# Expert weights gathered in two parts, and three buffers for the normalised rows

### What does this kernel compute?

```python
x = x + _layernorm(attn(_layernorm(x)))        # q, k, v, g, o: five 1024x1024 products
x = x + _layernorm(ffn(_layernorm(x)))
# ffn, on xf of 1024 columns:
combine = (one_hot(idx) * weights[..., None]).sum(1)      # top 2 of 16, from 2 of 4 groups
h = silu(xf @ We1 + be1) * (xf @ We3 + be3)               # per expert, 1024 -> 512
y = sum over experts of combine * (h @ We2 + be2)         # 512 -> 1024
z = silu(xf @ ws1 + bs1) * (xf @ ws3 + bs3) @ ws2 + bs2   # shared, 1024 -> 1024 -> 1024
return y + z
```

### Which lines change?

The cast copies of the weights stand in two DRAM tensors, W1 with W3 (`wx13`) and W2 (`wx2`), and each expert is cast by two transfers. Each tile's buffer is filled by two gathers with a set of semaphores each: W1 with W3 is asked for when up(j) is done, W2 when down(j) is done. A tile's scatter is issued one step later in GpSimd's program. x2 has three buffers, two of them in the space of `combine_fm`; a tile of x is reloaded one tile later than before.

```diff
-    wxbf = nc.dram_tensor("wxbf", [E * 128, WROW], BF16, kind="Internal").ap()
+    wx13 = nc.dram_tensor("wx13", [E * 128, 8 * D], BF16, kind="Internal").ap()
+    wx2 = nc.dram_tensor("wx2", [E * 128, 4 * D], BF16, kind="Internal").ap()
...
+    x2_alt = nc.alloc_sbuf_tensor_at("x2_alt", [128, 2, D], BF16, offset=at(combine_fm))
+    def x2_at(t):
+        return x2_alt[:, t % 3 - 1, :] if t % 3 else x2_bf[:, :]
...
             for t in range(NT):
                 b = (NPT + t) % XR
                 sp.wait_ge(s_x2, t + 1)
-                sp.dma_start(out=x2d_t[:, t, :], in_=x2_bf[:, :]).then_inc(s_x2d, 16)
+                sp.dma_start(out=x2d_t[:, t, :], in_=x2_at(t)).then_inc(s_x2d[t % 3], 16)
                 sp.dma_start(out=xscr_t[:, t, :], in_=xtile[:, b, :]).then_inc(s_spill[b], 16)
-                if t + XR < NT:
-                    sp.wait_ge(s_spill[b], 16 * (t // XR + 1))
-                    sp.dma_start(out=xtile[:, b, :], in_=x_own_t[:, t + XR, :]).then_inc(s_x[b], 16)
+                if 0 < t and t - 1 + XR < NT:
+                    c = (NPT + t - 1) % XR
+                    sp.wait_ge(s_spill[c], 16 * ((t - 1) // XR + 1))
+                    sp.dma_start(out=xtile[:, c, :], in_=x_own_t[:, t - 1 + XR, :]).then_inc(s_x[c], 16)
...
             def expert_cast(e):
-                pool.dma_start(out=wx3[e * 128:(e + 1) * 128, :, :], in_=wexp[e * 128:(e + 1) * 128, :, :]).then_inc(s_xc, 16)
+                rs = slice(e * 128, (e + 1) * 128)
+                pool.dma_start(out=wx13_c[rs, :, :], in_=wexp[rs, 0:8, :]).then_inc(s_xc, 16)
+                pool.dma_start(out=wx2_c[rs, :, :], in_=wexp[rs, 8:12, :]).then_inc(s_xc, 16)
...
-            def weights(j):
+            def up_weights(j):
                 k = tile_at(j)
-                pool.indirect_dma_start(out=wring[j % LANES][:, :], out_offset=None, in_=wxbf[:, :],
+                pool.indirect_dma_start(out=wring[j % LANES][:, 0:8 * D], out_offset=None, in_=wx13[:, :],
                                         in_offset=off(ap=widx[:, k:k + 1], axis=0),
-                                        bounds_check=last_row, oob_is_err=False).then_inc(s_wg[j % LANES], 16)
+                                        bounds_check=last_row, oob_is_err=False).then_inc(s_wg13[j % LANES], 16)
+            def down_weights(j):
...
             for j in range(3):
-                weights(j)
+                up_weights(j)
                 tokens(j)
+                if j > 0:
+                    down_weights(j - 1)
+            down_weights(2)
             pool.wait_ge(s_su3, 32)
-            weights(3)
+            up_weights(3)
+            down_weights(3)
...
             for j in range(NJ):
-                k = tile_at(j)
                 if j + 4 < NJ:
-                    pool.wait_ge(s_y, 2 * (j + 1))
-                    pool.wait_ge(s_wg[j % LANES], 16 * (j // LANES + 1))
-                    weights(j + 4)
+                    pool.wait_ge(s_u3, j + 1)
+                    pool.wait_ge(s_wg13[j % LANES], 16 * (j // LANES + 1))
+                    up_weights(j + 4)
+                if j > 0:
+                    if j + 3 < NJ:
+                        pool.wait_ge(s_y, 2 * j)
+                        pool.wait_ge(s_wg2[(j - 1) % LANES], 16 * ((j - 1) // LANES + 1))
+                        down_weights(j + 3)
+                    scatter(j - 1)
+                    if j + 4 < NJ:
+                        pool.wait_ge(s_xgT, j + 2)
+                        pool.wait_ge(s_xg[(j + 1) % 3], 16 * ((j + 1) // 3 + 1))
+                        tokens(j + 4)
...
             def up(j):
-                pe.wait_ge(s_wg[j % LANES], 16 * (j // LANES + 1))
+                pe.wait_ge(s_wg13[j % LANES], 16 * (j // LANES + 1))
...
             def down(j):
                 w = wring[j % LANES]
+                pe.wait_ge(s_wg2[j % LANES], 16 * (j // LANES + 1))
                 pe.wait_ge(s_hTe, j + 1)
...
                     act.wait_ge(s_nmr3, t)
-                    if t > 1:
-                        act.wait_ge(s_tb, tuse["x", t - 2])
-                        act.wait_ge(s_x2d, 16 * (t - 1))
-                    act.activation(x2_bf[:, :], xtile[:, (NPT + t - 1) % XR, :], AF.Identity,
+                    if t == 2:
+                        act.wait_ge(s_brow, 3)
+                    if t > 3:
+                        act.wait_ge(s_tb, tuse["x", t - 4])
+                        act.wait_ge(s_x2d[(t - 1) % 3], 16 * ((t - 1) // 3))
+                    act.activation(x2_at(t - 1), xtile[:, (NPT + t - 1) % XR, :], AF.Identity,
                                    bias=nmr[:, 6 + (t - 1) % 2, :], scale=rstd[:, 6 + (t - 1) % 2, :]).then_inc(s_x2, 1)
```

More of the change, by code:

```diff
@@ L307, in build_nc @@
         s_ct, s_cev = sem("comb_tr"), sem("combine_ready")
-        s_xc, s_x2d = sem("expert_cast"), sem("x2_stored")
+        s_xc, s_x2d = sem("expert_cast"), tuple(sem(f"x2_stored{i}") for i in range(3))
         s_ws13, s_ws2 = tuple(sem(f"ws13_{i}") for i in range(4)), sem("ws2")
@@ L312, in build_nc @@
         s_hot, s_wix, s_tok = sem("hot_ready"), sem("widx_ready"), sem("tok_ready")
-        s_wg = tuple(sem(f"wgather{i}") for i in range(LANES))
+        s_wg13 = tuple(sem(f"w13gather{i}") for i in range(LANES))
+        s_wg2 = tuple(sem(f"w2gather{i}") for i in range(LANES))
         s_xg = tuple(sem(f"xgather{i}") for i in range(3))
@@ L416, in ln1 @@
                 rsqrt(i % 4, s_nmr)
-            wx3 = wxbf.rearrange("r (c d) -> r c d", d=D)
+            wx13_c, wx2_c = wx13.rearrange("r (c d) -> r c d", d=D), wx2.rearrange("r (c d) -> r c d", d=D)
             def shared_piece(c):
@@ L476, in _ @@
             last_row, last_y = pool.to_reg(E * 128 - 1), pool.to_reg(2 * TCORE - 1)
-            def weights(j):
+            def up_weights(j):
                 k = tile_at(j)
-                pool.indirect_dma_start(out=wring[j % LANES][:, :], out_offset=None, in_=wxbf[:, :],
+                pool.indirect_dma_start(out=wring[j % LANES][:, 0:8 * D], out_offset=None, in_=wx13[:, :],
                                         in_offset=off(ap=widx[:, k:k + 1], axis=0),
-                                        bounds_check=last_row, oob_is_err=False).then_inc(s_wg[j % LANES], 16)
+                                        bounds_check=last_row, oob_is_err=False).then_inc(s_wg13[j % LANES], 16)
+            def down_weights(j):
+                k = tile_at(j)
+                pool.indirect_dma_start(out=wring[j % LANES][:, 8 * D:12 * D], out_offset=None, in_=wx2[:, :],
+                                        in_offset=off(ap=widx[:, k:k + 1], axis=0),
+                                        bounds_check=last_row, oob_is_err=False).then_inc(s_wg2[j % LANES], 16)
             def tokens(j):
@@ L487, in tokens @@
                                         in_offset=off(ap=tokx[:, k:k + 1], axis=0)).then_inc(s_xg[j % 3], 16)
-            pool.wait_ge(s_xc, 16 * E)
-            pool.wait_ge(s_x2d, 16 * NT)
+            pool.wait_ge(s_xc, 32 * E)
+            for k in range(3):
+                pool.wait_ge(s_x2d[k], 16 * len(range(k, NT, 3)))
             for t in range(NT - XR, NT):
@@ L502, in _, with scatter @@
                 tokens(j)
-            for j in range(NJ):
+            def scatter(j):
                 k = tile_at(j)
-                if j + 4 < NJ:
-                    pool.wait_ge(s_y, 2 * (j + 1))
-                    pool.wait_ge(s_wg[j % LANES], 16 * (j // LANES + 1))
-                    weights(j + 4)
                 pool.wait_ge(s_ye0, j + 1)
@@ L515, in _ @@
                                         bounds_check=last_y, oob_is_err=False).then_inc(s_ysc[j % 4], 16)
[L516 to L519, removed]
+            for j in range(NJ):
+                if j + 4 < NJ:
[8 more added lines that the diff above has]
+                    scatter(j - 1)
+                    if j + 4 < NJ:
+                        pool.wait_ge(s_xgT, j + 2)
+                        pool.wait_ge(s_xg[(j + 1) % 3], 16 * ((j + 1) // 3 + 1))
+                        tokens(j + 4)
+            scatter(NJ - 1)
             for t in range(NT):
@@ L659, in _ @@
                     pe.wait_ge(s_x2, t - 1)
-                    to_tbank("x", t - 2, x2_bf)
+                    to_tbank("x", t - 2, x2_at(t - 2))
                 if t > 0:
@@ L685, in _ @@
             pe.wait_ge(s_x2, NT - 1)
-            to_tbank("x", NT - 2, x2_bf)
+            to_tbank("x", NT - 2, x2_at(NT - 2))
             pe.wait_ge(s_tbe, tuse["m", NT - 1])
@@ L716, in _ @@
             pe.wait_ge(s_x2, NT)
-            to_tbank("x", NT - 1, x2_bf)
+            to_tbank("x", NT - 1, x2_at(NT - 1))
             shared_up(2)
@@ L1211, in _ @@
                                           ALU.add))
+            for k in range(1, 3):
+                dve.wait_ge(s_x2d[k], 16 * len(range(k, NT, 3)))
             for k, bank in enumerate((pT, pQT)):
```

### Where does the old version spend its time?

One profiled execution on the slowest core, in us unless ns is written; L12 is line 12 of the kernel. 1 busy time (PEld: TensorE's weight loads), 2 busy tenths in 40 slices (PEclk: granted clock), 3 DMA queues, 4 the chain that ended last, 5 costly groups with the idle time before them and its releaser, 6 DMA issues.

```text
span 1440.5 us, 23116 instructions; the slowest of 8 cores (1389.2 to 1440.5 us)
## 1 busy us (share of the span) xinstructions
PE 1241.1 (86%) x7869; PEld 623.6 (43%) x7869; DVE 847.1 (59%) x1345; ACT 405.5 (28%) x465; POOL 326.1 (23%) x534
## 2 busy tenths in 40 slices
PE   0679999999999998898899958999779988998773
PEld 0335555555554454454454524444335444444221
DVE  0558888888887787687787736622222222222787
ACT  0212222222222334334333412122223332232122
POOL 0201111111111121122212220012344444342223
PEclk9989999999999999999999979999999999999997
DMA  9988898988971774675476497074786578586992
GB/s 188 207 198 110 147 159 145 158 148 150 156 132 15 111 92 99 132 107 100 117 147 110 69 153 132 1 285 192 255 248 234 151 252 304 175 235 206 282 387 119
DMA packets 55728, 238.01 MB, mean 165 GB/s; under 512 B 13487, under 2 KB 22063, under 8 KB 50368
## 3 DMA queue, kind: packets, MB, share of 16 engines
q0 software_dynamic: 29184, 152.93, 54.7%
q1 hardware_dynamic: 24128, 75.22, 15.6%
q10 hardware_dynamic: 2304, 8.39, 1.4%
HBM read 357.15 MB, written 95.94 MB: 315 GB/s over the span
## 4 chain that ended last, share of the span: by engine, by line
PE 51%; DMA 24%; DVE 12%; issue 6%; SPq 4%; ACT 2%; POOL 1%; DVEq 0%; POOLq 0%; ACTq 0%
PE pS L537 12%; DMA wring<-wxbf,widx 10%; DMA x2d<-x_bf 8%; PE pA L537 7%; PE pB L537 7%; PE pS L759 4%; PE pS L705 3%; DMA xtile<-x_pre 3%; DMA ws<-wshr 3%; PE pT L532 3%; PE pA L759 2%; PE pB L759 2%; PE pO L780 2%; PE pKT L780 2%; DVE bnb L943 2%
## 5 line engine op out<-in xcount | busy, mean ns | idle before, releaser
L537 PE MATMUL pS<-wvT,xlnfm 128*128 128x512 bf16 x848 | 193.5, 382 | 0.0
L404 POOL TENSOR_SCALAR ve<-mv 128x1 f32<-128x1 f32 x112 | 37.3, 333 | 651.1 <-DVE mv L946 650.9
L537 PEld LDWEIGHTS pS<-wvT,xlnfm 128*128 128x128 bf16 x848 | 81.3, 98 | 88.8 <-issue 2.4
L480 POOL DMA_INDIRECT wring<-wxbf,widx x47 | 47.3, 1007 | 271.9 <-PE pKT L780 123.7
L537 PE MATMUL pA<-wkT,xlnfm 128*128 128x512 bf16 x424 | 101.8, 384 | 1.4 <-ACT xlnfm L825 1.4
L537 PE MATMUL pB<-wkT,xlnfm 128*128 128x512 bf16 x424 | 100.3, 379 | 0.0
L759 PE MATMUL pS<-wring,XgT 128*128 128x512 bf16 x368 | 89.1, 386 | 0.0
L943 DVE BATCH_NORM_STATS2 bnb<-xtile 128x6 f32<-128x512 f32 x80 | 55.0, 687 | 52.6 <-DMA vdec_sb<-vdec 39.4
L818 ACT ACTIVATE xln_bf<-xtile,nmr,rstd 128x1024 bf16<-128x1024 f32 x64 | 78.7, 1231 | 10.0 <-POOL nmr L409 10.0
L1240 DVE TENSOR_TENSOR htm<-pB,h 128x512 bf16<-128x512 f32 x24 | 16.6, 692 | 103.3 <-PE pB L759 103.3
L1233 DVE COPY Yb<-pKT 128x512 f32<-128x512 f32 x47 | 32.5, 692 | 69.7 <-PE pKT L780 69.7
(11 more groups left out here) (330 smaller groups left out, 2400.2 us busy)
## 6 DMA issues: line engine op xcount, KB each, us to landing
wxbf<-wexp POOLq DMA_DIRECT2D x16, 3072.0 KB, 32.7
xtile<-x_pre SPq DMA_DIRECT2D x48, 512.0 KB, 17.2
xtile<-x_own SPq DMA_DIRECT2D x16, 512.0 KB, 4.0
xscr<-xtile SPq DMA_DIRECT2D x16, 512.0 KB, 9.5
ya<-ysc SPq DMA_DIRECT2D x16, 512.0 KB, 15.2
yb<-ysc SPq DMA_DIRECT2D x16, 512.0 KB, 17.7
out<-obuf ACTq DMA_DIRECT2D x16, 512.0 KB, 6.9
x2d<-x_bf SPq DMA_DIRECT2D x16, 256.0 KB, 8.3
```

The lines of the kernel that those rows point to most:

```text
L537: last = pe.matmul(bank, xf[:, ch * 128:(ch + 1) * 128], wT[wname][:, ch, hf * 512:(hf + 1) * 512], start=(ch == 0), stop=(ch == 7))
```

### What were the times without the change?

| what | value |
|---|---|
| time, median of 3 runs | 1434.73 us (1427.97 to 1466.27) |
| the profiled execution, its own time | 1442.2 us |
| its span on the slowest core (core 5); all cores | 1440.5 us; 1389.2 to 1440.5 us |
| TensorE busy, share of the span | 1241.1 us, 86% |
| TensorE busy from 500 to 720 us (own tiles) | 194.83 of 220 us |
| TensorE busy from 720 to 830 us (own tiles) | 105.11 of 110 us |
| TensorE busy from 990 to 1330 us (expert tiles) | 92.78 + 93.13 + 117.64 of 340 us |
| DMA share in these three stretches | 0.70, 0.72, 0.72 |
| from one expert tile's first product to the next's, nothing waiting (998.36 to 1004.64 us) | 6.28 us |
| issues of the weight gather on GpSimd, 47 | 1007 ns each |

### Faster or slower?

The edit saved 0.9% of the run time.

| | before | after |
|---|---|---|
| time, median of 18 executions | 1441.32 us | 1426.8 us |
| ratio after to before, 95% interval | | 0.991 [0.988, 0.994] |
| span of the profiled execution, slowest core | 1440.5 us (core 5) | 1431.9 us (core 4) |
| spans of its eight cores | 1389.2 to 1440.5 us | 1395.8 to 1431.9 us |
| mean of the eight spans | 1413.5 us | 1411.4 us |

The kernel is faster by 0.9%, some 13 us, and not by 50.

The account below looks back on a forecast made before the run. It took TensorE to set the time where the change acts, standing still at two places: 1435 less 18 us in the own tiles and 32 us in the expert tiles gave 1385 us, between 1362 and 1415.

Parts of the forecast that it names:

- Three x2 buffers take 18 us off the path: Own tiles: ScalarE no longer waits for x2's store, so TensorE's 28.1 us of waits for transposed m shrink; 18 us removed.
- What is removed lies on the path: Whole kernel: the 18 us from own tiles and 32 us from expert tiles both come off the time in full.
- The other cores gain the 18 us too: Own tiles of the other cores, 1389 to 1423 us: they gain 18 us too, so the slowest should not be left behind.
- The earlier gathers take 32 us off: Expert tiles: weights asked for sooner remove 32 of 42 us, from TensorE's 34.1 us of waits and about 8 us slower products.
- The way to no gain that it named: Expert tiles: DMA-bound gathers overlap and land later, the wait moves to W2 or tokens; 1440 us, no chance of its own.
- Its other half: GpSimd's in-order queue, a microsecond longer per tile, delays scatters and tokens, so the 18 us are given back too.

### Why was the prediction wrong?

The main cause: the change made the own tiles longer by nearly as much as it made the expert tiles shorter, in the profiled execution. In the mean of the cores the first of the shared experts' products, which follows the own tiles, came at 852.5 us and not at 836.2, and the expert tiles shrank from 332.8 to 313.6. The loss is the reload of x, moved one tile later: it then goes out beside an expert's cast and lands after 32 us where VectorE has 24.6. VectorE waited for it 17.5 us in the mean and 38.8 on the slowest core, and never before. With each cast issued some 16 us earlier, 6 us behind a reload instead of 4 us ahead of one, and the late reload kept, those waits were 0, the first shared product came at 825.8 us, and the kernel took 0.970 of the time before in place of 0.991. With the reload alone put back, it took 0.982 [0.975, 0.988]: by these two ratios the late reload cost some 13 us, though the intervals adjoin (that of the change is [0.988, 0.994]).

- *Three x2 buffers take 18 us off the path.* This is the step that failed. The wait was removed as foreseen (ScalarE's waits for the store went from 36.3 us in the mean to 0, TensorE's for the transposed m from 11.8 to 1.7), but the own tiles did not get shorter. The diff's other half, the later reload, was described and given no price; the question that was not asked is how long before its use the reload now goes out, and beside which transfer. With the x2 part alone the kernel took 1.002 [0.998, 1.006] of the time before. Nor did the buffers pay with the reload put back: that kernel took 1424.85 us, the one with the split gathers alone 1421.3 and 1422.1.
- *What is removed lies on the path.* Not all of it. When the own tiles end sooner, TensorE stands before the shared experts' weights, whose load is asked for at the end of the own tiles and beside the last cast: 5.7 us before, 10.8 with the split gathers alone, 15.0 with the reload put back, 0.3 with the casts shifted.
- *The other cores gain the 18 us too.* They could not: before, core 3 did not wait for the store at all and core 5 waited 67.6 us. All was sized on the slowest core's rows. The loss then fell most on a core that had waited less: core 4 became the slowest, with 41.3 us more ahead of the shared products and 20.4 us less in the expert tiles.
- *The earlier gathers take 32 us off.* Right for the core that it was read from: core 5's expert tiles went from 340.6 to 308.0 us. In the mean it was 19.2, since the other cores had waited less (17.8 to 31.5 us). No wait for weights is left on any core; that for the tokens rose from 0.2 to 7.6 us. Whether GpSimd's longer program has a part in that was not tried.
- *The way to no gain that it named, gathers bound by the DMA engines whenever they are asked for,* is refuted for the gathers: with the split alone, expert tiles took 316.8 us and no gather was waited for, and with the whole change the DMA share of core 5's expert tiles rose from 0.71 to 0.82. Its other half, a gain given back in the own tiles, came about by another way: the reload, not the scatters.
- *A cast in two transfers* was taken as free, and whether it is stays open. With the split alone the first shared product came at 840.3 us against 836.2, all of it more waiting for the shared weights; with the whole change it came at 852.5 against 845.8 with the x2 part alone. Each is one profiled execution, and the differences are no larger than the shifts of the kernel before from one set of executions to another (mean spans of 1413.5, 1416.0 and 1425.2 us).

Behind the stalls of both kernels in the own tiles stands the same thing: a tile's transfers that go out while a cast is in flight land about when the cast does. Before, on core 5, a cast landed at 543.3 us, and the store issued 1.4 us behind it at 543.5. After, on core 4, a cast landed at 599.7, and the reload issued 3.8 us behind it at 601.1. In the kernel before, shifting the casts alone gave 0.989 [0.983, 0.995], as much as the whole change.

### What carries over to other kernels?

When a change takes away a wait and moves a transfer, price both: for each moved transfer, read from the trace when it is issued, which large transfer is then in flight, and when its first reader is ready. A wait can do useful work by holding a transfer back past a busy stretch. Where small transfers stall beside a large one, first try to move the issue of the large one; here that took a few lines and cured more than another buffer. What counts is how much of the large transfer is left: a store issued 1.4 us behind a cast took 30.2 us to land, one issued 17.1 us behind a cast 14.1 us.

### What did the runs show that was not expected?

- A load of 512 KB that landed in 4.3 us in the median before (core 4) took 32.3 us when issued 3.8 us after a 3 MB cast by another engine's queue, and the DMA share of the own tiles was only 0.60: a low mean share says nothing of such a stretch. (The shares 0.70, 0.72 and 0.72 in the table of the kernel before are those of three parts of its expert tiles, cut at 1100 and 1200 us; its own tiles had 0.61.)
- The cast in two transfers landed later than in one, but not on every core: in the mean of the cores' medians over the own tiles' eight casts, the second transfer, of 1 MB, landed 27.3 us after its issue, the one of 3 MB before after 24.8; core by core it was from 5.7 us sooner to 8.8 us later.
- The stalls before were uneven over cores that run the same own tiles, and the cast's own time orders them: where the own tiles' casts landed after 20.1 us in the median (core 3), ScalarE waited 0 us for the stores, and after 21.8, 22.5, 24.7, 26.0, 26.6, 27.5 and 29.2 us (core 5) it waited 8.5, 12.5, 30.8, 52.7, 58.0, 60.2 and 67.6 us. Undisturbed, one normalised tile x2 follows another after 23.7 us, so a store held up much longer stands in the way of the next. Why the same cast takes longer on one core than on another, no run here shows.
